# Moving one half of a Mamba2 output projection ahead of the last chunk

## The chip, the cores and the metric

The kernel runs on one core of one Trainium2 chip. The metric is the device time of one execution in microseconds (us); lower is better. The core's engines work side by side, each through its own instruction queue in order, and are tied together by semaphores: TensorE (matrix products into the eight PSUM banks), VectorE (DVE), ScalarE (ACT), GpSimd (POOL) and SyncE (SP), which issues the DMAs. In the profile TensorE has two rows, PE for matmuls and PEld for weight loads.

## The reference

Four sequences of 1024 rows of 128 go through four layers, each followed by a residual sum and a layer norm. The change touches the end of the first layer's Mamba2 mixer only:

```python
def _L0_attn_ref(x, ...):                       # Mamba2 mixer, then a gated MLP
    zxbcdt = _rmsnorm(x) @ in_proj_w.T          # z, x/B/C, dt
    xBC = silu(causal_conv4(xBC)); dt = softplus(dt + dt_bias)
    h = exp(dt * A) * h + dt * x * B            # scan over the 1024 steps, 4 heads of 64
    y = h @ C + D * xs
    y = y * silu(z)
    y = y * rsqrt(mean(y * y) + 1e-05) * norm_w
    x = x + mixer_scale * (y @ out_proj_w.T)
    h = _rmsnorm(x)
    return x + mlp_scale * (silu(h @ gate_w.T) * (h @ up_w.T) @ down_w.T)
x = layernorm(x + _L0_attn_ref(x, ...))
x = layernorm(x + _L0_ffn_ref(x, ...))          # top 2 of 8 experts, weighted sum
x = layernorm(x + _L1_attn_ref(x, ...))         # 16 heads, relative position bias
x = layernorm(x + _L1_ffn_ref(x, ...))          # top 2 of 8 experts, capacity 512
```

## The kernel before

The kernel is one program with an order written out by hand for each engine. Its first part, up to about 563 us, runs the Mamba2 mixer, its MLP, the first expert layer and the preparation of attention. It is a software pipeline over the four sequences in six slots:

```python
SLOTS = [(0, None, None), (1, 0, None), (2, 1, 0), (3, 2, 1), (None, 3, 2), (None, None, 3)]
```

In a slot, `m` is the sequence in the mixer, `p` the one in the MLP and the first expert layer, `q` the one that is prepared for attention. Then come attention (from about 563 to 1330 us), the second expert layer and the end.

The mixer cuts a sequence into eight chunks of 128 steps (`NT = 8`). The loop `for c in range(NT)` exists on every engine. For chunk c TensorE computes the carried state's part (`chunk_carried`, into bank STUB, columns 256 to 511), the state update and the front of chunk c + 1, and the chunk's output (`chunk_out`, 12 matmuls into bank YB). VectorE scales the carried part (`chunk_scaled`, L1874), and after each second chunk it forms `gate` (L1886 and L1889): the sum with D x, and the product with silu(z). ScalarE squares the product (`gated_squares`, L1271).

`mix_out(m, H)` is the output projection of half H (four tiles of 128 rows), with the sums of squares of the same rows: 16 matmuls into MIX_BANK[H] (bank OUTB for half 0, YB for half 1) and into columns 0 to 7 of bank STUB. Half 0 needs chunks 0 to 3 gated; half 1 needs chunks 4 to 7 gated, and mix_variance(0) done. `mix_variance` (L1893) copies the sums out of PSUM, GpSimd takes the inverse root (L1483, L1485), and `mix_norm` (L1903) applies it and adds the input: that is the mixer's result x1, which the next slot's projections and the MLP wait for.

`expert_pair(p, k)` multiplies two tiles of rows with four experts (two matmuls of 128x512, four records in the trace); `experts_scaled(p, k)` (L1968) adds the eight results with their gates on VectorE. In chunk 7's turn of the loop stands pair 6, behind the loop pair 7 (`LAST_PAIR`), which is followed on VectorE by `expert_statistics` and `mix_norm(m, 1)`. `input_norm(m + 1)` (L1800) scales the next sequence's input, `input_turned` transposes it. `keep_clock` issues matmuls whose result nobody reads. Matmuls have the line of a helper (L587, transposes L580 and L643), so they are told apart by their tiles: `ps<-w_out,space` and `ps<-ones,space` are mix_out, `ps<-w_exp,xnT` an expert pair, `ps<-space 128*64` and `ps<-ident,space` within a chunk chunk_out, `ps<-hst,space` chunk_carried.

Of the kernel before, what the change touches and what calls it, by code (L numbers as in the profile page):

```python
# [27 lines left out]
NT = L // P  # L28
# [86 lines left out]
def build(nc, t):  # L115

    with ExitStack() as ctx:
# [245 lines left out]
        def bank(i):  # L363
            return ps[:, i, :]
# [211 lines left out]
        def _(pe):  # L576
# [6 lines left out]
            def tile(a, n):  # L583
                return a[:, n * P:(n + 1) * P]

            def mm(out, lhsT, rhs, first=True, last=True):
                return nc.tensor.matmul(out, lhsT, rhs, start=first, stop=last)  # L587
# [4 lines left out]
            def keep_clock(at, n):  # L592

                for _ in range(n):
                    mm(bank(at), ident16[:], ones16[:].unsqueeze(1).to_broadcast([P, HT, P]))
# [50 lines left out]
            def chunk_after(b, c):  # L646

                pe.wait_ge(S.aU_ready, NT * b + c + 1)
                if c >= 1:
                    pe.wait_ge(S.l_ready, NT * b + c)  # L650
                mm(bank(SEGB), after[:], aU[:, c % 2].rearrange("p h n -> p (h n)")).then_inc(S.seg_psum, 1)
# [35 lines left out]
            def mix_out(b, H):  # L687

                pe.wait_ge(S.gated, HT * b + 2 * H + 2)
                pe.wait_ge(S.sq_ready, HT * b + 2 * H + 2)  # L690
                if H == 0:
                    pe.wait_ge(S.late_ready, N_LATE)
                    pe.wait_ge(S.h_ready, NT * b + NT)
                    pe.wait_ge(S.yt_ready, NT * b + NT)
                    if b >= 1:
                        pe.wait_ge(S.experts_used, 2 * E * (b - 1) + 12)
                else:
                    pe.wait_ge(S.y_used, NT * b + NT)
                    pe.wait_ge(S.mix_var, 2 * b + 1)
                for i in range(HT):  # L700
                    n = H * HT + i
                    for j in range(2):
                        mm(tile(bank(MIX_BANK[H]), i), tile(zg[:, j], n), w_out[:, j], j == 0, j == 1)
                    for j in range(2):
                        last = mm(bank(STUB)[:, n:n + 1], tile(y1[:, j], n), ones[:, 0:1], j == 0, j == 1)
                last.then_inc(S.mix_psum, 1)
# [121 lines left out]
            for m, p, q in SLOTS:  # L828
                if m is not None:
                    step_sizes(m)  # L830
                    for i in range(4):
                        project(m, i)
                    decay_sums(m)
                if p is not None:
                    pe.wait_ge(S.w_late, LATE_LOADED)
                    if m is None:
                        pe.wait_ge(S.x1_ready, 2 * B)
                        keep_clock(OUTB, 20)
                    rows_turned_mlp(p)
                    if m is not None:  # L840
                        keep_clock(SEGB, 6)
                for n in range(2 * HID_TILES):
                    if p is not None:
                        hidden(p, n)
                    if m is not None:
                        project(m, 4 + n)
                if p is not None:
                    down(p, 0)
                    down(p, 1)
                if m is not None:  # L850
                    if m == 0:
                        keep_clock(5, 22)
                    chunk_front(m, 0)
                    chunk_after(m, 0)
                if q is not None:
                    if p is None:
                        score_pair(8)
                        score_pair(9)
                        keep_clock(OUTB, 24)
                    rows_turned_tail(q)  # L860
                    if p is None:
                        score_pair(10)
                    qkv(q)
                for c in range(NT):
                    if m is not None:
                        chunk_carried(m, c)
                        if c < NT - 1:
                            chunk_state(m, c)
                            chunk_front(m, c + 1)
                            chunk_after(m, c + 1)  # L870
                    if p is not None and c == BIAS_AT:
                        gates_turned(p)
                    if p is not None and c in PRODUCTS_AHEAD:
                        if m is None and c == 3:
                            keep_clock(5, 8)
                        expert_pair(p, PRODUCTS_AHEAD[c])
                        if m is None and PRODUCTS_AHEAD[c] in PAIRS_IN_SUMS:
                            score_pair(PAIRS_IN_SUMS[PRODUCTS_AHEAD[c]])
                    if m is not None:
                        chunk_out(m, c)  # L880
                        if c == NT - 1:
                            mix_out(m, 0)
                    if p is not None:
                        if c == 0:
                            rows_turned_moe(p)
                        if c == 1:
                            route0(p)
                        if c == 2 and m is None:
                            keep_clock(YB, 10)
                            score_pair(0)  # L890
                            score_pair(1)
                        if c == BIAS_AT:
                            expert_biases(p)
                        if c in PRODUCTS_BEHIND:
                            expert_pair(p, PRODUCTS_BEHIND[c])
                            if m is None and PRODUCTS_BEHIND[c] in PAIRS_IN_SUMS:
                                score_pair(PAIRS_IN_SUMS[PRODUCTS_BEHIND[c]])
                if m is not None:
                    mix_out(m, 1)
                if p is not None:  # L900
                    expert_pair(p, LAST_PAIR)
                if m is not None and m + 1 < B:
                    input_turned(m + 1)
# [773 lines left out]
        def _(dve):  # L1677
# [350 lines left out]
            for m, p, q in SLOTS:  # L2028
# [44 lines left out]
                for c in range(NT):  # L2073
                    if m is not None and c < NT - 1:
                        chunk_carry(m, c)
                        chunk_scaled(m, c)
                        chunk_inputs(m, c + 1)
                        chunk_weights(m, c + 1)
                    if m is not None and c == NT - 1:
                        chunk_scaled(m, c)  # L2080
                        if m == 0:
                            position_parts(2)
                        gate(m, c // 2)
                        mix_variance(m, 0)
                        if m + 1 < B:
                            input_norm(m + 1)
                    if p is not None:
                        if c == 0:
                            for H in range(2):
                                normalise(xa, x2, H, 0, 6 * p + H)  # L2090
                        if c == 1:
                            route_logits(p, 6, b_route0)
                            route_shift(p)
                        if c == 2:
                            route_shares(p)
                            route_best(range(NT))
                        if c == HT - 1:
                            route_which(range(NT))
                            route_picks()
                            gate_parts(p)  # L2100
                    if p is not None:
                        for k in SCALED_AT.get(c, ()):
                            experts_scaled(p, k)
                            if c == BIAS_AT:
                                bias_added(p)
                                expert_statistics(p, 0)
                            if m is None and k in MAXIMA_IN_SUMS:
                                for pair in MAXIMA_IN_SUMS[k]:
                                    pair_max(pair)
                    if q is not None and p is not None and c < 2:  # L2110
                        cut_rest(q, c)
                    if m is not None and c % 2 == 1 and c < NT - 1:
                        gate(m, c // 2)
                if m is not None:
                    mix_norm(m, 0)
# [243 lines left out]
```

## Time and profile before

| | |
|---|---|
| median of 3 runs | 1495.54 us (1491.6 to 1498.02) |
| the profiled execution | 1495.54 us, its span 1493.8 us |
| TensorE matmuls busy | 1360.7 us (91%) |
| VectorE busy | 1094.7 us (73%) |
| ScalarE busy | 858.6 us (57%) |
| GpSimd busy | 275.5 us (18%) |
| mean granted TensorE clock | 0.96 |

Busy time says how long an engine had an instruction in work, not that it set the pace. Matmul records overlap a little, so the length of a block of matmuls is read from its start to the start of the next block. The granted clock is a share of full speed: 1.00 is 2.4 GHz, 0.50 is 1.2 GHz. In the timeline a row is a run of like instructions, with the time that the engine stood idle before it and what released it in brackets.

### The profile page before, as it was taken

Reading aid. Unit: us, or ns where it says so; the run is one execution under the profiler, and the core shown is the slowest. Engines: PE = TensorE matmul, PEld = TensorE weight load, DVE = VectorE, ACT = ScalarE, POOL = GpSimd, SP = SyncE. Lnnn points to the kernel's source line nnn. Section 1 sums busy time; section 2 is a strip of 40 time slices with the busy share of each in tenths; the row PEclk is TensorE's granted clock in tenths of the full one; section 3 lists DMA queues with packets and bytes.
Section 4 is the critical chain, followed back from the end, with each engine's and each line's share of the span. In section 5 each row is a group of like instructions: output and inputs, shape, how many; then the busy total and the mean of one; then the engine's idle time right before and its main releaser. Section 6 shows DMA issues by size and latency. Waiting matters only on the chain.

```text
span 1493.8 us, 20205 instructions
## 1 busy us (share of the span) xinstructions
PE 1360.7 (91%) x6944; PEld 568.4 (38%) x6944; DVE 1094.7 (73%) x2228; ACT 858.6 (57%) x1746; POOL 275.5 (18%) x409
## 2 busy tenths in 40 slices
PE   6999898898879779999999999999999999984886
PEld 3556445455545322222233232333322333212452
DVE  6776896777775887888888888888888887813023
ACT  5564264435413226777777777777777777771142
POOL 2212121121112030000001102302005020062362
PEclk9999999999899989999999999999999999996899
DMA  4080001100209221110011101110111000000135
GB/s 131 1 213 15 1 1 57 62 1 1 104 1 170 104 104 38 23 22 19 5 23 41 23 1 30 44 41 2 23 23 44 2 2 1 2 11 22 45 101 178
DMA packets 47367, 64.53 MB, mean 43 GB/s; under 512 B 9726, under 2 KB 34881, under 8 KB 45426
## 3 DMA queue, kind: packets, MB, share of 16 engines
q1 hardware_dynamic: 44194, 59.00, 15.2%
q0 software_dynamic: 3072, 4.25, 0.9%
q8 instruction: 56, 0.92, 0.3%
q14 instruction: 45, 0.37, 0.1%
HBM read 33.24 MB, written 32.03 MB: 44 GB/s over the span
## 4 chain that ended last, share of the span: by engine, by line
PE 60%; DVE 8%; issue 3%; ACT 2%; POOL 1%; DMA 0%; DVEq 0%; ACTq 0%; POOLq 0%
PE ps L587 58%; DVE smax L2023 3%; DVE x L1968 2%; PE ps L580 2%; ACT space L1390 1%; POOL expert_in L1582 1%; DVE st L1732 1%; ACT space L1411 0%; PE ps L918 0%; DVE x_all L1750 0%; PE ps L1050 0%; ACT space L1432 0%; DMA expert_in<-space,slot 0%; DVE mv L1737 0%; DMA space<-expert_in 0%
## 5 line engine op out<-in xcount | busy, mean ns | idle before, releaser
L587 PE MATMUL ps<-space 128*32 128x512 f32 (+5 forms) x4608 | 849.1, 477 | 38.9 <-DVE space L1874 12.2
L2023 DVE TENSOR_REDUCE smax<-ps 128x1 f32<-128x1024 f32 x512 | 605.1, 1220 | 115.3 <-PE ps L587 109.2
L1390 ACT ACTIVATE space<-ps 128x512 f32<-128x512 f32 x1024 | 555.3, 594 | 211.5 <-PE ps L587 210.9
L587 PEld LDWEIGHTS ps<-space 128*32 128x32 f32 (+5 forms) x4608 | 248.8, 110 | 620.7 <-ACT space L1390 328.7
L1483 POOL TENSOR_SCALAR eps_sum<-mv 128x4 f32<-128x4 f32 x32 | 7.3, 229 | 623.4 <-DVEq L1739 622.9
L1248 ACT ACTIVATE btok<-ps 128x128 f32<-128x128 f32 x32 | 8.9, 278 | 124.3 <-issue 102.4
L587 PE MATMUL ps<-ones,ident 128*128 128x512 bf16 x228 | 60.7, 428 | 17.4 <-POOLq L1586 12.3
L1968 DVE SCALAR_TENSOR_TENSOR x<-ps,gsel,x 128x128 f32<-128x128 f32 x256 | 69.1, 343 | 7.0 <-PE ps L587 6.6
L587 PE MATMUL ps<-w_exp,xnT 128*128 128x512 f32 x128 | 62.2, 609 | 12.1 <-DVE x L1968 12.1
L1833 DVE SCALAR_TENSOR_TENSOR space<-space,conv_w 128x512 f32<-128x512 f32 x96 | 71.2, 750 | 2.3
L1582 POOL DMA_INDIRECT expert_in<-space,slot x64 | 62.9, 983 | 37.5 <-issue 19.3
L587 PE MATMUL ps<-space,w_in 128*128 128x512 f32 x96 | 60.5, 741 | 4.5 <-ACT space L1192 1.9
L2279 DVE TENSOR_TENSOR space<-space,ps 96x512 f32<-96x512 f32 x16 | 10.9, 683 | 71.0 <-ACT space L1419 71.0
L1512 POOL TENSOR_TENSOR space<-space,decay 128x256 f32<-128x256 f32 x28 | 17.1, 612 | 159.9 <-issue 113.8
L1863 DVE TENSOR_TENSOR space<-space,Gm 128x512 f32<-128x512 f32 x32 | 24.6, 769 | 26.6 <-ACT space L1254 26.6
L587 PEld LDWEIGHTS ps<-ones,ident 128*128 128x128 bf16 x228 | 24.6, 109 | 51.2 <-issue 19.9
L1485 POOL TENSOR_TENSOR rstd<-eps_sum,neg_half 128x4 f32<-128x4 f32 x40 | 41.6, 1039 | 3.3
L1265 ACT ACTIVATE aU<-upto,av 128x128 f32<-128x128 f32 x128 | 40.6, 395 | 0.0
L580 PE MATMUL ps<-ident,space 128*128 128x128 f32 x192 | 28.7, 280 | 11.9 <-DVE space L1800 11.2
L587 PE MATMUL ps<-xnT,w_gate 128*128 128x512 f32 x64 | 34.5, 620 | 5.6 <-DVE space L1922 4.8
L1661 POOL DMA_INDIRECT expert_out<-space,ex_ids x32 | 31.1, 971 | 38.4 <-ACT space L1426 31.1
L587 PEld LDWEIGHTS ps<-w_exp,xnT 128*128 128x128 f32 x128 | 23.0, 193 | 37.1 <-issue 18.5
(242 smaller groups left out, 1398.4 us busy)
## 6 DMA issues: line engine op xcount, KB each, us to landing
q_rows<-space SPq DMA_DIRECT2D x24, 256.0 KB, 2.4
k_rows<-space SPq DMA_DIRECT2D x24, 256.0 KB, 3.0
space<-k_rows SPq DMA_DIRECT2D x16, 384.0 KB, 5.3
space<-q_rows SPq DMA_DIRECT2D x16, 384.0 KB, 6.8
expert_out<-x_all SPq DMA_DIRECT2D x2, 2048.0 KB, 18.6
space<-expert_out SPq DMA_DIRECT2D x4, 1024.0 KB, 8.7
v_rows<-space SPq DMA_DIRECT2D x4, 668.0 KB, 3.5
space<-v_rows SPq DMA_DIRECT2D x4, 668.0 KB, 6.5
```

The lines of the kernel that those rows point to most:

```text
L580: last = nc.tensor.transpose(tile(dst, i), src(i), ident[:])
L587: return nc.tensor.matmul(out, lhsT, rhs, start=first, stop=last)
L1265: last = nc.scalar.activation(aU[:, c % 2, h], upto[:], ACT.Copy, scale=av[:, c, h:h + 1])
L1390: nc.scalar.activation(prob[:, QUAD * (step % PROB_SETS) + unit % QUAD, :], bank(STB + unit % 2), ACT.Exp)\
L1485: g.tensor_tensor(out, eps_sum[:, 0:n], neg_half[:, 0:n], ALU.pow).then_inc(done, 1)
L1512: g.tensor_tensor(xw[:, c % 2], xdt[:, c % 2], decay[:, 0, c].unsqueeze(2).to_broadcast([P, SSM_HEADS, SSM_DIM]), ALU.mult).then_inc(S.xw_ ...
L1582: g.indirect_dma_start(expert_in, bass.IndirectOffsetOnAxis(ap=slot[:, k, i:i + 1], axis=0), xrow[:, i, k, :], None, bounds_check=E * CAPA ...
L1661: g.indirect_dma_start(expert_out, bass.IndirectOffsetOnAxis(ap=ex_ids[:, e % 2, i:i + 1], axis=0), ex_out[:, e % 2, i, :], None, bounds_c ...
L1833: ins = v.scalar_tensor_tensor(out, raw[:, f, lo + k:lo + k + HALF], conv_w[:, f, k:k + 1], out, ALU.mult, ALU.add)
L1863: v.tensor_tensor(Wm[:, c % 2], EL[:, c % 2], Gm[:, c % 2].unsqueeze(1).to_broadcast([P, SSM_HEADS, P]), ALU.mult).then_inc(S.w_ready, 1)
L1968: ins = v.scalar_tensor_tensor(x2[:, i, :], tiles4(EXPERT_BANKS[k][w])[:, e, :], gsel[:, i, HT * (k % 2) + e:HT * (k % 2) + e + 1], x2[:, ...
L2023: v.tensor_reduce(smax[:, N % 2, i:i + 1], ps[:, b0:b0 + 2, :].rearrange("p k n -> p (k n)"), AX.X, ALU.max).then_inc(S.s_max, 1)
```

## The change

On TensorE, mix_out(m, 0) is issued in chunk 7's turn of the loop right after chunk_carried(m, 7), ahead of expert_pair(p, 6) and chunk_out(m, 7), instead of behind them. On VectorE, gate(m, 3) is issued at the end of that turn, behind mix_variance(m, 0), input_norm(m + 1) and experts_scaled(p, 6), instead of ahead of them. The waits inside these functions are the same.

```diff
@@ -868,6 +868,8 @@
                             chunk_state(m, c)
                             chunk_front(m, c + 1)
                             chunk_after(m, c + 1)
+                        else:
+                            mix_out(m, 0)
                     if p is not None and c == BIAS_AT:
                         gates_turned(p)
                     if p is not None and c in PRODUCTS_AHEAD:
@@ -878,8 +880,6 @@
                             score_pair(PAIRS_IN_SUMS[PRODUCTS_AHEAD[c]])
                     if m is not None:
                         chunk_out(m, c)
-                        if c == NT - 1:
-                            mix_out(m, 0)
                     if p is not None:
                         if c == 0:
                             rows_turned_moe(p)
@@ -2080,7 +2080,6 @@
                         chunk_scaled(m, c)
                         if m == 0:
                             position_parts(2)
-                        gate(m, c // 2)
                         mix_variance(m, 0)
                         if m + 1 < B:
                             input_norm(m + 1)
@@ -2109,7 +2108,7 @@
                                     pair_max(pair)
                     if q is not None and p is not None and c < 2:
                         cut_rest(q, c)
-                    if m is not None and c % 2 == 1 and c < NT - 1:
+                    if m is not None and c % 2 == 1:
                         gate(m, c // 2)
                 if m is not None:
                     mix_norm(m, 0)
```

## Rows read from the trace of the kernel before

**Rows 1.** The page: the chain that ended last, shares of the span by engine.
```profile
PE 60%; DVE 8%; issue 3%; ACT 2%; POOL 1%; DMA 0%; DVEq 0%; ACTq 0%; POOLq 0%
```

**Rows 2.** Timeline, TensorE, end of pass 2: start, us, instruction [idle before <-releaser].
```profile
303.17 0.59 PE L587 MATMUL ps<-hst,space 128*128 128x256 f32 x2
304.05 1.98 PE L587 MATMUL ps<-w_exp,xnT 128*128 128x512 f32 x4 [0.29 <-DVE x L1968]
306.67 0.44 PE L587 MATMUL ps<-space 128*64 128x128 f32 x4 [0.64 <-DVE space L1874]
...
308.15 0.61 PE L587 MATMUL ps<-w_out,space 128*128 128x128 f32 x4
...
312.13 0.68 PE L587 MATMUL ps<-w_out,space 128*128 128x128 f32 x4 [0.35 <-DVE mix_sq L1893]
...
315.69 1.96 PE L587 MATMUL ps<-w_exp,xnT 128*128 128x512 f32 x4
317.49 1.04 PE L580 MATMUL ps<-ident,space 128*128 128x128 f32 x8
...
322.76 2.04 PE L587 MATMUL ps<-space,w_in 128*128 128x512 f32 x2 [0.52 <-DVE x L1903]
```

**Rows 3.** Timeline, VectorE, end of pass 2.
```profile
306.11 0.42 DVE L1874 TENSOR_TENSOR space<-ps,decay 128x256 f32<-128x256 f32 x1
308.42 0.87 DVE L1886 SCALAR_TENSOR_TENSOR space<-space,d_col,ps 128x256 f32<-128x256 f32 x2 [1.90 <-PE ps L587]
...
311.82 0.16 DVE L1893 COPY mix_sq<-ps 128x4 f32<-128x4 f32 x1 [1.80 <-PE ps L587]
...
313.11 2.15 DVE L1968 SCALAR_TENSOR_TENSOR x<-ps,gsel,x 128x128 f32<-128x128 f32 x8
315.18 1.12 DVE L1903 SCALAR_TENSOR_TENSOR x<-ps,rstd_mix,xin 128x128 f32<-128x128 f32 x4
...
317.76 2.16 DVE L1968 SCALAR_TENSOR_TENSOR x<-ps,gsel,x 128x128 f32<-128x128 f32 x8 [1.40 <-PE ps L587]
...
321.49 1.13 DVE L1903 SCALAR_TENSOR_TENSOR x<-ps,rstd_mix,xin 128x128 f32<-128x128 f32 x4 [0.24 <-DVE mv L1737]
```

**Rows 4.** Timeline, ScalarE, the squares of pass 2's last gated pair.
```profile
310.06 0.63 ACT L1271 ACTIVATE space<-space 128x512 f32<-128x512 f32 x1 [8.34 <-DVE space L1889]
```

**Rows 5.** Timeline, TensorE and VectorE, end of pass 0.
```profile
73.12 0.44 PE L587 MATMUL ps<-space 128*64 128x128 f32 x4 [0.61 <-DVE space L1874]
...
78.58 0.68 PE L587 MATMUL ps<-w_out,space 128*128 128x128 f32 x4 [0.35 <-DVE mix_sq L1893]
...
83.96 1.13 DVE L1903 SCALAR_TENSOR_TENSOR x<-ps,rstd_mix,xin 128x128 f32<-128x128 f32 x4 [1.48 <-POOL rstd_mix L1485]
```

**Rows 6.** Timeline, TensorE, end of pass 3.
```profile
432.44 0.44 PE L587 MATMUL ps<-space 128*64 128x128 f32 x4 [0.64 <-DVE space L1874]
...
437.89 0.68 PE L587 MATMUL ps<-w_out,space 128*128 128x128 f32 x4 [0.34 <-DVE mix_sq L1893]
...
448.53 6.33 PE L587 MATMUL ps<-ones,ident 128*128 128x512 bf16 x20 [5.10 <-DVE x L1903]
```

**Rows 7.** Timeline, TensorE, two pauses.
```profile
163.84 1.55 PE L587 MATMUL ps<-w_exp,xnT 128*128 128x512 f32 x3 [1.83 <-DVE x L1968]
...
226.46 1.55 PE L587 MATMUL ps<-xnT,w_gate 128*128 128x512 f32 x2 [2.04 <-DVE space L1922]
```

**Rows 8.** Windows, TensorE: stretch, length, busy (records), granted clock, DMA share, GB/s.
```profile
128.05:134.65 6.60, 6.60 (x25) 0.50 0.00 0
...
160.00:170.00 10.00, 7.82 (x32) 1.00 0.00 0
...
227.05:230.35 3.30, 3.30 (x5) 0.50 0.00 0
```

**Rows 9.** Timeline, TensorE, the sixteen routing matmuls in two slots.
```profile
138.12 1.85 PE L587 MATMUL ps<-w_route,xnT 128*128 128x8 f32 x16
...
489.72 3.48 PE L587 MATMUL ps<-w_route,xnT 128*128 128x8 f32 x16 [0.69 <-ACT xnT L1139]
```

## The prediction

> **What bounds the kernel now.** I read the page first. By the chain that ended last the span is 60% TensorE's and only 8% VectorE's [rows 1]: the attention part that fills the last two thirds is a stream of matmuls. The change does not touch it. It touches one place that is passed four times, the end of a Mamba2 pass (m = 0 to 3), at about 73 to 86, 180 to 196, 306 to 322 and 432 to 448 us. So I went to the timeline of these four places, engine by engine. What matters is whether the order of work there is a chain (each step released by the one before) or has slack.
>
> In pass 2 it is a chain. VectorE scales chunk 7's carried output at 306.11; chunk_out(7) starts at 306.67, mix_out(0) follows at 308.15; mix_out(1) starts at 312.13 after a pause of 0.35 us, released by mix_variance(0); then the last expert pair at 315.69 [rows 2]. Inside mix_out(0)'s 3.50 us VectorE does gate(3) (308.42) and ScalarE the squares of its result (310.06 for 0.63 us) [rows 3, 4]: both are done at 310.69, 1.4 us before mix_out(1) needs them. Behind mix_out(1), VectorE waits 1.40 us for the last expert pair (317.76), does its sums and the statistics, and then mix_norm(1) at 321.49 [rows 3]; TensorE waits for that (322.76) [rows 2], the next pass's step sizes queue behind it on VectorE. Nothing between mix_out(1) and the next pass has slack. In pass 3, 448.53 shows it plainly: TensorE stands 5.10 us until mix_norm(1) is done [rows 6].
>
> **The change, part by part.** No instruction is added or removed; two things move.
>
> *TensorE.* mix_out(0) goes ahead of expert_pair(6) and chunk_out(7). It still waits for chunk_scaled(7), because it writes the bank that chunk_scaled(7) reads, and, from pass 1 on, for the scaling of pair 5. Both are over when chunk_out(7) starts today, so it starts where chunk_out(7) does, at 306.67. But TensorE's queue is in order: expert_pair(6), which today runs at 304.05, inside the wait for chunk_scaled(7) [rows 2], is now queued behind that wait. Its cover is gone. What it costs is its whole length, 317.49 - 315.69 = 1.80 us by the last pair's rows [rows 2].
>
> *VectorE.* gate(3) goes behind mix_variance(0), input_norm and experts_scaled(6). It needs chunk_out(7), which is now the last of the three TensorE blocks; mix_out(1) needs gate(3) and ScalarE's squares. What mix_out(0) hid now stands open.
>
> The new times for pass 2, all lengths from [rows 2 to 4]:
> - mix_out(0) 306.67, for 3.50 (308.15 to 311.65): 310.17
> - expert_pair(6), 1.80: 311.97; chunk_out(7), 308.15 - 306.67 = 1.48: 313.45
> - mix_variance(0) at 310.35 and input_norm to 311.6: early, both hidden under expert_pair(6)
> - experts_scaled(6) starts 0.27 us behind its pair (as 317.76 stands to 317.49): 312.24, for 315.18 - 313.11 = 2.07: 314.31
> - gate(3): its input is there at 313.45 + 0.27 = 313.72, but VectorE is busy until 314.31; 1.64 us until ScalarE starts (308.42 to 310.06): 315.95; squares 0.63: 316.58
> - mix_out(1): one semaphore step of 0.15 (311.98 to 312.13): 316.73
>
> Today it starts at 312.13, so it is **4.60 us later**. As a sum from the end of chunk_scaled(7): new 3.50 + 1.80 + 0.27 + 2.07 + 1.64 + 0.63 + 0.15 = 10.06; old 1.48 + 3.50 + 0.48 (mix_variance and its two steps) = 5.46. Pass 3 has the same pitch (432.44 to 437.89 is 5.45 [rows 6]) and pass 1 repeats it; the missing input_norm of pass 3 was hidden, so it changes nothing. Three times 4.60 = 13.8.
>
> Pass 0 has no expert work: mix_out(0) 73.12 to 76.62, chunk_out(7) to 78.10, gate(3) at 78.37, + 1.64 + 0.63 + 0.15 = 80.79 against 78.58 [rows 5]: **2.2 us later**. Behind it are mix_variance(1), the root on GpSimd and mix_norm(1), which waits 1.48 us for that root [rows 5]: a chain as well. Together **16.0 us**.
>
> Does something come earlier? mix_variance(0) does, by 1.47 us, and so GpSimd's root for half 0. But mix_norm(0) is now queued behind gate(3): 315.9 instead of 315.18 in pass 2. Its users, ScalarE's squares and the next pass's first projection at about 321, have over 4 us of slack. I count it as nothing; if they had no slack it would cost 0.7. The order of semaphores is otherwise the same, no DMA is moved or passed, and the row stores of the passes keep their distance to the work that releases them.
>
> *The clock.* In the trace, long pauses of TensorE are followed by a stretch at half clock. The pause of 2.04 us ahead of 226.46 is followed by a granted clock of 0.50 from 227.05 to 230.35, one that ends at 126.6 by 0.50 from 128.05 to 134.65 [rows 7, 8]. Between 50 and 560 us I count six pauses of 2.04 us or more (up to the 5.10 of pass 3), all with such a stretch in or right behind them; of eight pauses of 1.75 to 1.91 us only one has it, and 160 to 170, with one of 1.83, shows 1.00 [rows 7, 8]. Half clock (1.2 instead of 2.4 GHz) doubles these small matmuls too: sixteen routing matmuls took 3.48 us at 489.72, 1.85 at 138.12 [rows 9]. The change makes seven such pauses: in passes 1 to 3 one of 2.9 us ahead of mix_out(0) (the place where expert_pair(6) ran) and one of 3.1 ahead of mix_out(1), in pass 0 one of 2.5. Each low stretch of 3.3 to 6.6 us costs half of itself where TensorE sets the pace: 1.65 to 3.3 us. Some of it falls into the pauses, where it costs nothing, so I take 2.0 each, near the lower bound: **14 us**. Bounds: 0 (the half-clock stretch that each of passes 0 to 2 already has a little later is only moved forward) and 7 x 3.3 = 23.
>
> The Trainium skill ("TensorE: Matmul & The Clock Gate", the part on a second failure mode) tells of a kernel whose matmul groups are parted by short waits on PSUM, and which loses throughput because the clock falls and recovers between bursts. By that rule the 14 us are due; without it the sum is 16.0 alone. The six pauses side with the rule.
>
> **The sum.** The profiled execution took 1495.54 us (span 1493.8), which is also the median of the three. 1495.5 + 16.0 + 14 = **1525.5 us**.
>
> **The rivals.**
> - *Order only, no clock* (10 in 100): the low stretches merely move. 1495.5 + 16.0 = 1511.5. For it: passes 0 to 2 pay for a low stretch now; against it: these follow sparse matmuls at the start of the next pass, which stay.
> - *Clock worse* (12 in 100): the clock stays low from the first pause to the next pass's projections, over 3.3 per pause: 1495.5 + 16 + 23 = 1534.5, or a little more.
> - *Nothing changes* (3 in 100): mix_out(1) had slack of 4.6 us to its users. 1495.5. It would need VectorE's wait of 1.40 us at 317.76 [rows 3] to be slack instead of a wait; a wait has none.
> - *Faster* (2 in 100): half 0 sets the next pass. Then mix_variance(0), 1.47 us earlier four times, would give 1495.5 - 5.9 = 1489.6. It decides only if the next pass's first projection waits for mix_norm(0); that ends at 316.3, and TensorE waits for the second one, at 322.76 [rows 2, 3].
>
> **How the numbers follow.** The forecast as such (sum with the clock between 8 and 20 us) has 73 in 100. The range takes in the rivals on both sides of it: 1508 (the order alone, less the few microseconds by which executions of one kernel differ) to 1537 (23 us of clock and a little). A measurement tells 0.5%, 7.5 us, from no change. Slower by more: 73 + 10 + 12 = 95; within: 3; faster: 2.
>
> **What the new profile would show.** In pass 2, mix_out(1) released by ScalarE's squares and not by mix_sq, 10 us behind the end of chunk_scaled(7); experts_scaled(6) right ahead of gate(3); TensorE idle 2.9 us where expert_pair(6) was, and 3 us ahead of mix_out(1); a granted clock of 0.50 within mix_out. The start of attention 16 us later if the clock does nothing, about 30 if it does. I would be wrong if mix_out(1) found something of slack behind it, if the clock held through the new pauses, or if its stretches in the attention part shift.

## The result and the profile after

The change makes the kernel slower: 1540.85 us (median of 4 runs, 1538.27 to 1545.18) against 1493.66 us for the kernel before beside it; the ratio is 1.0318 with a 95% interval of 1.0285 to 1.0352. That is 47 us, where 30 were forecast, and outside the range (1508 to 1537). The direction and the new order of the work came out as told; the price of the clock was much too low.

The profiled execution of the changed kernel took 1545.66 us, a little more than the median, so the traces are 50 us apart and not 47. All of it is lost ahead of attention. First the kernel before, then the changed one: the exponentials of attention (first and last start of the 1024), the same in length, 50.3 us later.

```profile
L1390 ACT ACTIVATE space<-ps x1024: 590/595/602, 565.3 to 1342.7; 128x512 f32<-128x512 f32 x171
```

```profile
L1390 ACT ACTIVATE space<-ps x1024: 591/596/602, 615.6 to 1393.1; 128x512 f32<-128x512 f32 x171
```

The timeline of the changed kernel, TensorE, end of pass 2, answers to [rows 2]:

```profile
325.18 0.59 PE L587 MATMUL ps<-hst,space 128*128 128x256 f32 x2
328.78 1.20 PE L587 MATMUL ps<-w_out,space 128*128 128x128 f32 x4 [3.00 <-DVE space L1874]
329.76 0.85 PE L587 MATMUL ps<-ones,space 128*128 128x1 f32 x4
...
335.60 3.36 PE L587 MATMUL ps<-w_exp,xnT 128*128 128x512 f32 x4
338.89 0.44 PE L587 MATMUL ps<-space 128*64 128x128 f32 x4
...
343.85 0.68 PE L587 MATMUL ps<-w_out,space 128*128 128x128 f32 x4 [3.32 <-ACT space L1271]
...
349.39 3.29 PE L587 MATMUL ps<-w_exp,xnT 128*128 128x512 f32 x4
352.52 1.04 PE L580 MATMUL ps<-ident,space 128*128 128x128 f32 x8
```

VectorE in the same place answers to [rows 3]:

```profile
335.77 0.16 DVE L1893 COPY mix_sq<-ps 128x4 f32<-128x4 f32 x1 [7.25 <-PE ps L587]
335.85 1.29 DVE L1800 TENSOR_TENSOR space<-xin,rstd_in 128x512 f32<-128x512 f32 x2
339.42 2.16 DVE L1968 SCALAR_TENSOR_TENSOR x<-ps,gsel,x 128x128 f32<-128x128 f32 x8 [2.27 <-PE ps L587]
341.49 0.86 DVE L1886 SCALAR_TENSOR_TENSOR space<-space,d_col,ps 128x256 f32<-128x256 f32 x2
```

The order is the forecast one: TensorE stands 3.00 us where expert_pair(6) ran, and 3.32 us ahead of mix_out(1), which ScalarE's squares now release. VectorE goes from experts_scaled(6) straight into gate(3). But mix_out(0) takes 335.60 - 328.78 = 6.82 us, not 3.50, and the expert pair behind it 338.89 - 335.60 = 3.29, not 1.80. The windows of the changed kernel say why (granted clock in the fourth place):

```profile
82.50:95.90 13.40, 12.71 (x47) 0.50 1.25 174
188.30:198.30 10.00, 9.61 (x36) 0.50 0.00 1
202.00:215.50 13.50, 12.02 (x44) 0.50 0.00 1
328.30:338.30 10.00, 9.52 (x36) 0.50 0.00 0
345.30:352.00 6.70, 6.70 (x25) 0.50 0.00 0
468.20:478.20 10.00, 9.93 (x36) 0.50 0.01 2
481.90:492.00 10.10, 8.78 (x35) 0.50 0.00 0
```

One half-clock stretch for each of the seven pauses, as counted ahead; but they last 6.7 to 13.5 us, not 3.3 to 6.6. They begin between 1.6 us ahead of the end of the pause and 1.5 us behind it, so that little of them falls into the pauses.

The start of the next pass (VectorE's first step-size instruction, or its residual sum in the slot after pass 3) gives the loss pass by pass:

| | before | after | lost in the pass | order, as forecast | the rest |
|---|---|---|---|---|---|
| pass 0 | 86.02 | 92.55 | 6.5 | 2.2 | 4.3 |
| pass 1 | 196.41 | 218.93 | 16.0 | 4.6 | 11.4 |
| pass 2 | 322.53 | 357.56 | 12.5 | 4.6 | 7.9 |
| pass 3 | 472.03 | 521.78 | 14.7 | 4.6 | 10.1 |

The rest is 33.7 us. Some 2 us of it are lost ahead of the new pauses: from its start to the first matmul behind chunk_scaled(7), pass 1 takes 96.1 us instead of 94.5, pass 2 109.9 instead of 110.3, pass 3 110.7 instead of 109.9. The stretches at half clock ahead of attention sum to 143 us in the changed kernel and to 78 in the one before, 65 more; half of that is 32.

### The profile page after: what moved, and what is told of

The parts are those of the page before. It is cut to its first block, busy times and chain, and to the rows that moved or that the text cites. A ratio compares the mean times of both kernels' runs of the same rounds, so it can differ in the third digit from the quotient of the medians.

```text
span 1543.9 us, 20205 instructions
## 1 busy us (share of the span) xinstructions
PE 1391.4 (90%) x6944; PEld 591.3 (38%) x6944; DVE 1094.7 (71%) x2228; ACT 858.4 (56%) x1746; POOL 275.5 (18%) x409
## 4 chain that ended last, share of the span: by engine, by line
PE 59%; DVE 8%; issue 3%; ACT 2%; POOL 1%; DMA 0%; DVEq 0%; ACTq 0%; POOLq 0%
PE ps L587 57%; DVE smax L2023 3%; DVE x L1968 2%; PE ps L580 1%; ACT space L1390 1%; POOL expert_in L1582 1%; DVE st L1732 1%; ACT space L1411 0%; PE ps L918 0%; DVE x_all L1750 0%; PE ps L1050 0%; ACT space L1432 0%; DMA expert_in<-space,slot 0%; DVE mv L1737 0%; DMA space<-expert_in 0%
## 5 line engine op out<-in xcount | busy, mean ns | idle before, releaser
L587 PE MATMUL ps<-w_exp,xnT 128*128 128x512 f32 x128 | 74.5, 712 | 11.3 <-DVE x L1968 11.3
L587 PE MATMUL ps<-ones,ident 128*128 128x512 bf16 x228 | 62.0, 435 | 17.4 <-POOLq L1586 12.3
L587 PE MATMUL ps<-space,w_in 128*128 128x512 f32 x96 | 55.9, 689 | 5.5 <-ACT space L1189 3.1
L587 PE MATMUL ps<-w_out,space 128*128 128x128 f32 x128 | 34.3, 416 | 21.4 <-ACT space L1271 11.7
L1271 ACT ACTIVATE space<-space 128x512 f32<-128x512 f32 x16 | 10.0, 626 | 65.8 <-DVE space L1889 65.8
L1512 POOL TENSOR_TENSOR space<-space,decay 128x256 f32<-128x256 f32 x28 | 17.1, 612 | 161.4 <-issue 115.1
L587 PEld LDWEIGHTS ps<-w_exp,xnT 128*128 128x128 f32 x128 | 26.8, 225 | 39.3 <-issue 22.9
```

The costliest lines, as they stand in the source:

```text
L1512: g.tensor_tensor(xw[:, c % 2], xdt[:, c % 2], decay[:, 0, c].unsqueeze(2).to_broadcast([P, SSM_HEADS, SSM_DIM]), ALU.mult).then_inc(S.xw_ ...
```

## The experiments

The fillers used below are `keep_clock` matmuls: 128x512 bf16, nobody reads them.

**Fillers in both kinds of new pause.** The edit is made to the changed kernel.

```diff
+                            if m >= 1:
+                                pe.wait_ge(S.l_ready, NT * m + NT)
+                                keep_clock(SEGB, 12)
                             mix_out(m, 0)
...
+                    pe.wait_ge(S.l_ready, NT * m + NT)
+                    keep_clock(SEGB, 13 if m >= 1 else 11)
                     mix_out(m, 1)
```

> The changed kernel, with matmuls that nobody reads (128x512 bf16, 12 ahead of mix_out(0) in passes 1 to 3, 11 or 13 ahead of mix_out(1) in all four) put into the new pauses. The order is that of the changed kernel. Clock theory: of the 47 us, 16 are the order and about 31 the half clock behind the new pauses, so this takes about 1494 + 16 = 1510 (1506 to 1515), mix_out(0) of pass 1 takes 3.5 us again and not 6.8. Rival, that mix_out and the expert pairs are slow for another reason that comes with the order (their operands or banks being in use at that moment): fillers change nothing or add time, 1541 or more.

Measured: 1513.51 us, ratio 1.0083 (1.0052 to 1.0115): by the ratio 12 us slower than before (8 to 17), where the changed kernel is 47. The order is the changed one, and the clock has come back. TensorE in pass 2 of this kernel:

```profile
313.89 2.75 PE L587 MATMUL ps<-ones,ident 128*128 128x512 bf16 x12
317.06 0.68 PE L587 MATMUL ps<-w_out,space 128*128 128x128 f32 x4 [0.42 <-DVE space L1879]
...
320.63 1.96 PE L587 MATMUL ps<-w_exp,xnT 128*128 128x512 f32 x4
322.52 0.44 PE L587 MATMUL ps<-space 128*64 128x128 f32 x4
...
324.00 2.97 PE L587 MATMUL ps<-ones,ident 128*128 128x512 bf16 x13
327.48 0.68 PE L587 MATMUL ps<-w_out,space 128*128 128x128 f32 x4 [0.51 <-issue]
```

mix_out(0) takes 320.63 - 317.06 = 3.57 us again, and mix_out(1) starts 10.42 us behind mix_out(0), where 10.06 was forecast (the last filler ends a little late; in passes 1 and 3 it is 10.07). Same instructions, same operands, same banks: so it is the clock. How much of it depends on the measure: attention starts 50.3 us late in the changed kernel's trace and 24.3 here (at 589.6), 26 less; the medians differ by 27 us, the two ratios to before by 35.

The order alone can now be measured. From the first matmul behind chunk_scaled(7) (the start of mix_out(0) here, of chunk_out(7) before) to the start of the next pass, this kernel takes 2.3, 4.6, 5.0 and 5.3 us more than before in passes 0 to 3, 17.1 in all, where 16.0 was the sum. The other 7 us of the 24.3 are lost elsewhere in the slots. Low stretches there explain about half of them (7 us more at half clock than before, ahead of attention); the rest stays open. About 4 us come back behind attention, where a low stretch of before is missing; more on that below. So the time of 12 us for this kernel is close to the 16.0 partly by luck.

**Fillers in the first, or in the second kind of pause alone.**

> The changed kernel with fillers only in the pauses ahead of mix_out(0), passes 1 to 3. Clock theory: three of the seven low stretches go; by pass 1 of the profile each costs 3.3 us on mix_out(0) and 1.6 on the expert pair behind it, 15 us in all: about 1526. If the clock falls anyway at the second pause the rest stays. Rival (another reason): 1541.

> The changed kernel with fillers only ahead of mix_out(1), in all four passes. Clock theory: four of the seven low stretches go, some 5 us each in passes 1 to 3 and 3 in pass 0: 18 less, about 1523. Rival (another reason for slow matmuls): 1541.

Measured: 1529.98 us, ratio 1.0206 (1.0186 to 1.0226), and 1526.15 us, ratio 1.0203 (1.0178 to 1.0229), 4 and 3 us more than expected. By the ratios each takes away about a third of the 47 us, by the medians 11 and 15 us. In the traces attention starts 39.3 and 34.3 us late instead of 50.3, so 11 and 16 us earlier, which adds up to the 26 of both. Both kinds of pause cost.

**TensorE's half of the change alone, VectorE's half alone.**

> Only TensorE's half of the change: mix_out(0) ahead of the expert pair and chunk_out(7), gate(3) where it was on VectorE. gate(3) need not wait for experts_scaled(6), so mix_out(1) is 4.0 instead of 4.6 us late in passes 1 to 3: the order costs 14. The pauses of TensorE stay, a little shorter (2.9 and 2.5 us). Clock theory: another 20 to 31 us, 1528 to 1540, close to the whole change. Rival, that VectorE's half is what costs (the late gate): about 1508.

> Only VectorE's half: gate(3) behind mix_variance(0), input_norm and experts_scaled(6), TensorE's order as before. From the rows of before, mix_out(1) comes 3.4, 5.5, 5.5 and 4.4 us later in passes 0 to 3: the order costs 18.8. One pause of 3.8 to 5.8 us per pass ahead of mix_out(1). Clock theory: 4 low stretches, each some 5 us on mix_out(1) and the pair behind it, less what falls into the longer pause: 12 to 20 more, 1524 to 1533. Rival without the clock: 1513.

Measured: 1542.51 us, ratio 1.0293 (1.0273 to 1.0313), and 1540.07 us, ratio 1.0258 (1.0225 to 1.0290). The rivals without the clock (1508, 1513) fall. TensorE's half came out 2.5 us above my upper end; for VectorE's half I was again too low, by 7 us or more: one long pause in each pass is nearly as dear as two. In its pass 1:

```profile
201.30 1.20 PE L587 MATMUL ps<-w_out,space 128*128 128x128 f32 x4 [5.75 <-ACT space L1271]
...
208.12 3.27 PE L587 MATMUL ps<-w_exp,xnT 128*128 128x512 f32 x4
```

The pause is 5.75 us, mix_out(1) takes 6.82. The halves don't add: either alone costs about what both cost.

**The expert pair keeps its cover, the rest of TensorE's half stays.** VectorE's order is that of before.

```diff
                         expert_pair(p, PRODUCTS_AHEAD[c])
...
                     if m is not None:
+                        if c == NT - 1:
+                            mix_out(m, 0)
                         chunk_out(m, c)
-                        if c == NT - 1:
-                            mix_out(m, 0)
```

> TensorE: expert_pair(6), then mix_out(0), then chunk_out(7); VectorE's order as before. The pair keeps its cover, and there is no pause ahead of mix_out(0). gate(3) and the squares are not hidden: mix_out(1) starts 3.50 + 1.48 + 0.27 + 1.64 + 0.63 + 0.15 = 7.67 us behind chunk_scaled(7) instead of 5.46, 2.2 us late in each pass, 8.8 in all. One pause of 2.5 us per pass. Order alone: 1503. Clock theory: 3 to 5 us more for each pause: 1515 to 1523.

Measured: 1526.53 us, ratio 1.0199 (1.0168 to 1.0231). In pass 1 mix_out(0) runs at full clock (190.46 to 194.09), mix_out(1) at half, 8.10 us behind the start of mix_out(0) instead of the expected 7.67 (7.75 in the other passes). The order part is about as told, the clock part above my upper end: the same term, too small again.

**The change in one pass.** mix_out and gate are moved for m == 2 only.

> The change in pass 2 alone, the other three passes as before. In the traces the changed pass 2 put 12.5 us between the kernels (35.0 late behind it, 22.5 ahead of it), of which 4.6 is the order. If the cost sits in each pass by itself: 1494 + 12.5 = 1507 (1503 to 1510). If a first change of the clock's pattern spoils the passes behind it too: more than 20, over 1514.

Measured: 1511.25 us, ratio 1.0086 (1.0051 to 1.0121). In the trace pass 2 loses 334.97 - 322.53 = 12.4 us, the passes ahead of it nothing (196.31 against 196.41), and attention starts 13.5 us late, so hardly more is lost behind it. The price is paid pass by pass. The timed median is 1.3 us above the expected range (1503 to 1510), which the interval reaches into.

**Why the low stretches last so long: wider sums.** Half of mix_out's matmuls have one column. Here, in the changed kernel, they get 64 equal ones, of which mix_variance reads one (its edit is left out here).

```diff
-mm(bank(STUB)[:, n:n + 1], tile(y1[:, j], n), ones[:, 0:1], j == 0, j == 1)
+mm(bank(STUB)[:, 64 * n:64 * n + 64], tile(y1[:, j], n), ones[:, 0:64], j == 0, j == 1)
```

> The changed kernel with mix_out's sums of squares taken 64 columns wide instead of 1 (equal columns, of which one is read): as many instructions, and at full clock no longer, as the weight loads set their pace. It asks why the low stretches last 10 us and not 3.4 or 6.8 as I assumed. If the one-column half of mix_out keeps the clock low once it has fallen: the stretches in mix_out are 3.4 to 6.8 us shorter, 8 to 20 us less than the changed kernel's 1541. If the clock stays low whatever the width: 1541 or more, as at half clock the wide sums take longer than thin ones.

Measured: 1528.49 us, ratio 1.0197 (1.0157 to 1.0237), 12 us less than the changed kernel by the two medians, 18 by the ratios. Its pass 2, TensorE:

```profile
322.64 0.68 PE L587 MATMUL ps<-w_out,space 128*128 128x128 f32 x4 [3.00 <-DVE space L1874]
323.16 0.56 PE L587 MATMUL ps<-ones,space 128*128 128x64 f32 x4
...
326.23 1.94 PE L587 MATMUL ps<-w_exp,xnT 128*128 128x512 f32 x4
...
333.06 1.20 PE L587 MATMUL ps<-w_out,space 128*128 128x128 f32 x4 [3.32 <-ACT space L1271]
```

The pause of 3.00 us is there, and mix_out(0) still runs at full clock: 326.23 - 322.64 = 3.59 us, against 3.50 with one column. The second pause does bring a low stretch, which ends at 338.3 inside mix_out(1). Windows of this kernel, with mix_out(0) in the first and in the last (pass 3, behind a pause of 3.01 us):

```profile
322.70:331.40 8.70, 7.04 (x48) 1.00 0.00 1
331.60:338.30 6.70, 5.24 (x25) 0.50 0.01 2
453.00:464.60 11.60, 7.10 (x48) 1.00 0.01 2
```

So a pause of 3 us did not bring the clock down by itself. The traces of all runs bear this out. In those with sums of one column and no fillers there, the clock falls at each of the ten pauses of 3.0 us ahead of mix_out(0) (the changed kernel, TensorE's half alone, fillers in the second pauses, the change in one pass), from 0.7 us ahead of the pause's end to 2.3 behind it. With the wide sums it falls at one of three. At the four pauses ahead of mix_out(1), 2.5 to 3.3 us long, it falls with wide sums too. In all, 102 us at half clock are left ahead of attention instead of 143, and attention starts 17.4 us earlier. Why a wide matmul helps, no run here shows.

**The start of the passes in the kernel before.** Two kernels with the order of before: one has 3 fillers behind `input_turned` and 2 between the first two projections, the other the step sizes' matmuls 64 columns wide instead of 4, without fillers.

> The kernel before, its order unchanged, with 3 fillers behind input_turned (into the wait of 0.8 us for ScalarE) and, from pass 1 on, 2 between the first and second projection (into the wait of 0.5 us for mix_norm(1)). If the low stretches at the start of passes 1 to 3 (3.4, 6.8, 6.8 us in the trace) go: 3 to 8 us faster, 1487 to 1491. If the thin matmuls of the step sizes bring the clock down whatever is beside them: the same as before, or up to 1 us slower.

> The kernel before with the step sizes' matmuls 64 columns wide instead of 4 (of which 4 are read). In its trace the clock falls right behind these sixteen matmuls at the start of passes 1 to 3 (87.1, 196.3 and 322.6 us; 3.4, 6.8 and 6.8 us long). If the thin matmuls bring it down: these stretches go, 4 to 8 us faster. If the pauses beside them do: the same as before.

Measured: ratio 0.9996 (0.9977 to 1.0014) and 0.9992 (0.9969 to 1.0015): no difference. Both edits keep the clock up at the start of passes 2 and 3. Windows of before, then of the kernel with wide step sizes (the one with fillers shows 1.00 as well):

```profile
194.00:204.00 10.00, 9.22 (x31) 0.66 0.00 1
320.00:332.00 12.00, 11.22 (x40) 0.72 0.00 0
```

```profile
194.00:204.00 10.00, 7.95 (x40) 1.00 0.00 1
320.00:332.00 12.00, 9.77 (x46) 1.00 0.00 0
```

Yet from the start of pass 2 to VectorE's residual sum of that slot it is 35.57 us with the wide step sizes and 35.58 before, in the slot of pass 3 35.64 in both. There VectorE sets the pace, and the half clock costs nothing. To keep the clock up there, either fillers in the pause or wider matmuls behind it were enough. The expected gain of 4 to 8 us took every low stretch for a cost; one off the path has none.

**Fillers into the wait at the end of pass 3 too, alone and with the wide step sizes.**

```diff
                     if m is None:
+                        keep_clock(SEGB, 20)
                         pe.wait_ge(S.x1_ready, 2 * B)
-                        keep_clock(OUTB, 20)
+                        keep_clock(OUTB, 8)
```

> The same, and at the end of pass 3 twenty fillers into the wait of 5.1 us for mix_norm(1), with 8 instead of 20 behind it. In the trace those 20 took 6.33 us, half of it at the low clock, and the transposes behind them could start when the second xn3 is ready, about 2 us before. 2 to 4 us faster than the run without it.

> The wide step sizes together with the fillers of the kernel that had them at the pass boundaries and at the end of pass 3. If neither was enough alone but both are needed: 6 to 12 us faster than before, 1483 to 1489. Otherwise within 3 us of it.

Measured: 1493.27 us, ratio 0.9989 (0.9971 to 1.0007), not told from before; and with the wide step sizes 1491.22 us, ratio 0.9958 (0.9938 to 0.9977): the one version that is faster than the kernel before, by 6 us (5 by the medians). The first was to be 2 to 4 us faster than the kernel without the fillers in pass 3 (1494.53) and is 1.3; the second is at the lower edge of the expected 6 to 12 by the ratio, and its median lies above 1483 to 1489. Where it gains is only partly seen. Its attention starts at 564.4, 0.9 us ahead of before; most of the 5.5 us between the two spans comes behind attention. Windows there, before and then this kernel:

```profile
1390.00:1415.00 25.00, 20.67 (x74) 0.86 0.21 54
```

```profile
1389.00:1414.00 25.00, 21.86 (x97) 1.00 0.25 67
```

The first has a stretch at half clock, the second none, in the same part of the program. The traces of all runs split here without exception. The six kernels with added fillers have no such stretch and take 923.8 to 924.4 us from the start of attention to the end; the other eight have it and take 928.2 to 928.7. TensorE's wait for a DMA (`expert_in`) ahead of it is 0.5 to 1.2 us in the six and 1.9 to 2.5 in the eight. How fillers ahead of attention bear on this wait stays open. Two of the six, the kernels of before with fillers alone, were no faster in time all the same, so these 4 us alone don't explain the 6.

## Why the prediction was wrong

- *The order of work: right.* mix_out(0) starts with chunk_scaled(7)'s end, expert_pair(6) behind it, gate(3) behind experts_scaled(6), mix_out(1) released by the squares. Pass 0 is the clean check: mix_out(1) was due at 80.79 and came at 80.89. With the clock held up, the first run above gives 10.42 us for 10.06 in pass 2, and 17.1 us for the four passes, where 16.0 was the sum. Nothing behind mix_out(1) had slack, as told.
- *Half 0 earlier gains nothing: right.* In pass 0 mix_variance(0) comes 1.4 us earlier (76.88 for 78.27) and nothing is gained by it. In pass 2 it doesn't even come earlier: at half clock it starts 7.0 us behind the start of mix_out(0), where before it started 5.15 us behind the start of chunk_out(7), the same point in the order.
- *A low stretch behind each of the seven pauses: right in number.*
- *"I take 2.0 each, near the lower bound": this is the term that failed.* The clock was to cost 14 us and cost 33.7, or 31.7 without what is lost ahead of the new pauses: 4.5 to 4.8 us for each of the seven, more than the upper bound of 3.3. Two things were wrong in it. The lengths, 3.3 to 6.6 us, were read off stretches with other work behind them; here they were 6.7 to 13.5 us. And "some of it falls into the pauses" hardly happened: by the windows above less than 4 us of 74 do, and TensorE was busy for 87 to 100% of each. The wide sums show what the forecast had not priced, that half of mix_out's matmuls move a single column: with 64 columns five of the seven pauses brought a low stretch, of 3.4 to 6.8 us. The prediction did name such matmuls (its "sparse matmuls at the start of the next pass"), and the trace of before had them: sixteen of 4 columns (the step sizes) stand ahead of the low stretches at 196.3 and 322.6 us, behind pauses of only 0.8 us.
- *Half of a low stretch is lost where TensorE sets the pace: right in sum.* 65 us more at half clock, 33.7 lost. For a single stretch the condition decides: the two at the start of passes 2 and 3 in the kernel before cost nothing.
- *The Trainium skill's* "TensorE: Matmul & The Clock Gate" (the part on a second failure mode) says that short waits between groups of matmuls make the clock fall and recover. The trace of the changed kernel agrees: 3.0 and 3.3 us of waiting, then 0.50; with the wide sums one wait of 3.00 us was followed by 1.00. Its remark in the first part, that the clock takes one of two values, agrees too: all seven stretches show 0.50 and nothing between.
- *The rivals.* "Clock worse" came nearest, with 12 in 100 and a price of 23 us that was itself too small (and not quite as told: in pass 2 the clock was back at full between the two low stretches); the range ended a little above it. "Order only", "nothing changes" and "faster" fall.

## What to carry to other kernels

When two blocks on TensorE change places, ask first what each of them covered: an expert pair that ran inside a wait costs its whole length as soon as it stands behind that wait. Then price the pause itself, and look at what follows it: a wait of 3 us ahead of mix_out(0) with its thin sums brought half clock in ten of ten cases here, with wider sums in one of three, and in the changed kernel the clock cost twice what the order did. Take the length of a low stretch from a place with like work behind it. A stretch at half clock is a cost only where TensorE sets the pace, so look for the engine that ends the next wait before you mend one.

## What the runs showed of the hardware

- Sums 64 columns wide took hardly longer than sums of one column at full clock (mix_out 3.59 against 3.50 us). In both, a weight load starts every 0.11 us (every 0.21 us at half clock), and the 32 of them fill the 3.5 us. With the wide sums a pause of 3.00 us left the clock at 1.00 in pass 2 where it fell to 0.50 with one column.
- In the changed kernel a low stretch once begun lasted up to 13.5 us, with TensorE busy for 12 of them.
- Stopping a fall was cheap: 11 to 13 matmuls of 128x512 bf16 in a pause, up to 2.97 us of otherwise idle time; seven such fillings saved 26 us in the traces, 27 by the medians and 35 by the ratios.
